# Layer-0 FFN weights: transposed layout, both picks by row gathers through DRAM, rounding by conversion on VectorE

### What is the reference?

```python
def _int4_block_qdq(w):                       # blocks of 16 along the last axis
    s = max(max(abs(wb)) / 7.0, 1e-8)
    return round(clip(wb / s, -8.0, 7.0)) * s

def _quant_w(w, reorder_index, select_num):   # columns picked, then quantised
    wr = w[:, reorder_index]
    ...
    return _int4_block_qdq(wq)

def _L0_ffn_ref(x, w_gate, w_up, w_down, ri_in, ri_mid):   # x 1024 x 512
    A, g = _quant_act(x2, ri_in, 128)         # columns of x picked by ri_in
    Wg, Wu = _quant_w(w_gate, ri_in, 128), _quant_w(w_up, ri_in, 128)   # 1376 x 512
    h = silu(A @ Wg.T * g) * (A @ Wu.T * g)
    Am, gm = _quant_act(h, ri_mid, 128)       # columns of h picked by ri_mid
    return Am @ _quant_w(w_down, ri_mid, 128).T * gm                    # 512 x 1376
```

### What was edited?

The host lays gate and up out transposed, in two column halves each, so that the pick by ri_in is a gather of rows. A unit is turned once, its block maxima, scales and the product that is rounded (VectorE writes it as int32) follow on VectorE for two or three units at a time, ScalarE turns the integers into floats, GpSimd multiplies by the scales, and the rows are stored to DRAM. The pick by ri_mid is a second gather, of those rows, through two buffers. The low parts of gate and up come from TensorE, which subtracts the high part in PSUM, and ScalarE. Down units are placed before, between and after gate and up. `pick`, which x still needs, is made in the next block.

```diff
+    for m, name in enumerate(("L0_ffn_w_gate", "L0_ffn_w_up")):
+        for h, part in enumerate(np.split(get(name).T, [HALF * P], 1)):      # HALF = 6
+            inputs[f"w_in{m}{h}"] = part
...
-        NR, NV, NQ, NS = 3, 3, 2, 2
+        NV, NG, NS, PER = 4, 2, 2, 3
...
+        units = down(0) + up(0) + up(1) + down(1) + down(2)
+        for count in (2, 2, 3, 3, 3, 2, 3, 3, 3, 2, 2, 2, 2, 2):
+            groups.append(range(at, at + count))
...
+        outs = {2: [0, 1], 3: [2, 3], 8: ["g0", "g1", "g2"], 9: ["g3", "g4", "g5"], 10: ["g6", "g7", "g8"],
+                11: [26, 27, "g9", "g10"], 12: [28, 29, "u0", "u1"], 13: [30, 31, "u2", "u3"]}
+        tail = [32, 33] + [f"u{i}" for i in range(4, len(IT))]
...
+                def store_up(n):                                             # SyncE
+                    sp.wait_ge(S["up_ready"], ups_before(n) + 1)
+                    sp.dma_start(w_up[m][r:r + rows], V[0:rows, n % NV]).then_inc(up_stored[n % NV], 16)
...
+                def gather_in(m, h):                                         # GpSimd
+                    for k in range(KC):
+                        pool.indirect_dma_start(wT[:, k, cols[h]], None, t[f"w_in{m}{h}"],
+                                                bass.IndirectOffsetOnAxis(ap=idx_in[:, k:k + 1], axis=0))\
+                            .then_inc(wT_gathered[h], 16)
...
+                def gather_out(j):
+                    if at >= NG:
+                        pool.wait_ge(S["out_psum"], number[tiles[at - NG]] + 1)
+                    if i == 0:
+                        ...                                                  # all of this matrix stored
+                    pool.indirect_dma_start(G[0:rows, at % NG], None, w_up[m],
+                                            bass.IndirectOffsetOnAxis(ap=idx[0:rows, i:i + 1], axis=0))\
+                        .then_inc(G_gathered[at % NG], 16)
+                for i in range(4):
+                    gather_down(i)
+                gather_in(0, 0)
+                gather_in(0, 1)
+                for i in range(4, len(IT)):
+                    gather_down(i)
+                for n in up_units(0):
+                    scale(n)
+                    if n == first[0] + HALF - 1:
+                        gather_in(1, 0)
+                gather_in(1, 1)
+                for i, n in enumerate(up_units(1)):
+                    scale(n)
+                    if i >= 2:
+                        gather_out(f"g{i - 2}")
+                for i in range(len(IT) - 2, len(IT)):
+                    gather_out(f"g{i}")
+                for i in range(len(IT)):
+                    gather_out(f"u{i}")
...
+                def subtract_hi(j):                                          # TensorE
+                    pe.matmul(bank_out(j)[:, :, 0:rows], minus[:], W[m][0][:, :, r:r + rows], start=False, stop=True,
+                              skip_group_check=True).then_inc(S["rest_psum"], 1)
...
+                def as_float(n):                                             # ScalarE
+                    act.activation(v, v.bitcast(I32), ACT.Copy).then_inc(S["as_float"], 1)
...
-                def clip(n):                                                 # VectorE
-                    dve.tensor_scalar(v, v, INT4_MAX, -INT4_MAX - 1, ALU.min, ALU.max)
+                        dve.tensor_tensor(blocks(v.bitcast(I32)), blocks(bank_w(n)[0:rows, 0:width_of(n)]),
+                                          bcast(rs[0:rows, u, i, 0:nb], BLK), ALU.mult).then_inc(S["scaled"], 1)
...
 def ffn0_gather_x(...)
+                sp.dma_start(ri[:], t["L0_ffn_ri_in"].partition_broadcast(P)).then_inc(S["ri_loaded"], 16)
...
+                dve.wait_ge(S["ri_loaded"], 16)
+                dve.tensor_copy(rif[:], ri[:]).then_inc(S["as_float"], 1)
+                for k in range(KC):
+                    dve.tensor_scalar(pick[:, k], rif[:], pidf[:, k:k + 1], None, ALU.is_equal).then_inc(S["pick_ready"], 1)
```

More of the change, by code:

```diff
@@ L55, in program @@
         keep = sb_in_stack(nc, whole)
+        w_up = [nc.dram_tensor(f"w_{n}_quantized", (I0, D), F32, kind="Internal").ap() for n in ("gate", "up")]
         w_down = nc.dram_tensor("w_down_quantized", (I0, D), F32, kind="Internal").ap()
@@ L767, in ffn0_prepare_weights @@
         S = {n: sem("p_" + n) for n in names.split()}
[L768 to L781, removed]
+        wT_gathered = [sem(f"p_wT_gathered{h}") for h in range(2)]
+        down_gathered = [sem(f"p_down_gathered{c}") for c in range(len(IC))]
+        up_stored = [sem(f"p_up_stored{q}") for q in range(NV)]
+        G_gathered = [sem(f"p_G_gathered{q}") for q in range(NG)]
@@ new lines, in ffn0_prepare_weights @@
+        down_stored = [sem(f"p_down_stored{q}") for q in range(NS)]
+        down = lambda c: [("down", r, c) for r in range(0, D, P)]
+        up = lambda m: [("up", m, i) for i in range(len(IT))]
+        units = down(0) + up(0) + up(1) + down(1) + down(2)
+        groups, at = [], 0
+        for count in (2, 2, 3, 3, 3, 2, 3, 3, 3, 2, 2, 2, 2, 2):
+            groups.append(range(at, at + count))
+            at += count
+        group_of = {n: s for s, ns in enumerate(groups) for n in ns}
+        is_up = lambda n: units[n][0] == "up"
@@ new lines, in ffn0_prepare_weights @@
+        rows_of = lambda n: IT[units[n][2]][1] if is_up(n) else P
+        width_of = lambda n: D if is_up(n) else IC[units[n][2]][1]
+        ups_before = lambda n: sum(is_up(i) for i in range(n))
+        downs_before = lambda n: n - ups_before(n)
+        up_units = lambda m: range(first[m], first[m] + len(IT))
+        first = {m: units.index(("up", m, 0)) for m in range(2)}
+        outs = {2: [0, 1], 3: [2, 3], 8: ["g0", "g1", "g2"], 9: ["g3", "g4", "g5"], 10: ["g6", "g7", "g8"],
+                11: [26, 27, "g9", "g10"], 12: [28, 29, "u0", "u1"], 13: [30, 31, "u2", "u3"]}
@@ new lines, in ffn0_prepare_weights @@
+        tail = [32, 33] + [f"u{i}" for i in range(4, len(IT))]
+        jobs = [j for s in sorted(outs) for j in outs[s]] + tail
+        number = {j: i for i, j in enumerate(jobs)}
+        tile_of = lambda j: ("gu".index(j[0]), int(j[1:]))
+        tiles = [j for j in jobs if isinstance(j, str)]
+        tiles_to = lambda j: sum(isinstance(i, str) for i in jobs[:number[j] + 1])
+        downs_out = [j for j in jobs if not isinstance(j, str)]
+        slices = lambda c: [(m - IC[c][0], m // P, w) for m, w in IT if IC[c][0] <= m < IC[c][0] + IC[c][1]]
@@ L788, in _ @@
                 sp.dma_start(idx[0:I0 - full * P, full:full + 1], t["ri_mid_rest"]).then_inc(S["idx_loaded"], 16)
[L789 to L798, removed]
-                    if rest:
-                        sp.dma_start(w_down[c + whole * P:c + width, r:r + P],
-                                     out[0:rest, n % NS, whole * P:(whole + 1) * P]).then_inc(stored[n % NS], 16)
-                    count[n % NS] += 2 if rest else 1
+                sp.dma_start(idx_in[:], t["ri_in_columns"]).then_inc(S["idx_loaded"], 16)
@@ new lines, in store_up, with store_down @@
+                def store_up(n):
+                    _, m, i = units[n]
+                    r, rows = IT[i]
+                    sp.wait_ge(S["up_ready"], ups_before(n) + 1)
+                    sp.dma_start(w_up[m][r:r + rows], V[0:rows, n % NV]).then_inc(up_stored[n % NV], 16)
+                def store_down(n):
+                    _, r, c = units[n]
+                    q = downs_out.index(n) % NS
+                    whole, rest = IC[c][1] // P, IC[c][1] % P
+                    start = IC[c][0]
+                    sp.wait_ge(S["out_done"], number[n] + 1)
+                    sp.dma_start(w_down[start:start + whole * P, r:r + P].rearrange("(i p) d -> p i d", p=P),
+                                 out[:, q, 0:whole * P].rearrange("p (i d) -> p i d", d=P)).then_inc(down_stored[q], 16)
+                    if rest:
+                        sp.dma_start(w_down[start + whole * P:start + IC[c][1], r:r + P],
+                                     out[0:rest, q, whole * P:(whole + 1) * P]).then_inc(down_stored[q], 16)
@@ L803, in _ @@
+                for s, ns in enumerate(groups):
+                    for n in ns:
+                        if is_up(n):
+                            store_up(n)
+                    for j in outs.get(s, []):
+                        if not isinstance(j, str):
+                            store_down(j)
+                for j in tail:
+                    if not isinstance(j, str):
+                        store_down(j)
                 for q in range(NS):
-                    sp.wait_ge(stored[q], 16 * count[q])
+                    sp.wait_ge(down_stored[q], 16 * sum(2 if IC[units[n][2]][1] % P else 1 for n in downs_out[q::NS]))
@@ L838, in _, with gather_down @@
[L838 to L846, removed]
+                pool.wait_ge(S["idx_loaded"], 48)
+                def gather_down(i):
+                    w = IT[i][1]
```

(167 more changed lines are left out.)

152 lines of the change are left out of this document (46 added, 106 removed).

### What does the profiler show before the change?

One profiled execution on the slowest core, in us unless ns is written; L12 is line 12 of the kernel. 1 busy time (PEld: TensorE's weight loads), 2 busy tenths in 40 slices (PEclk: granted clock), 3 DMA queues, 4 the chain that ended last, 5 costly groups with the idle time before them and its releaser, 6 DMA issues. The chain is left out here.

```text
span 1391.6 us, 20448 instructions
## 1 busy us (share of the span) xinstructions
PE 1205.7 (87%) x7247; PEld 1043.9 (75%) x7247; DVE 1028.5 (74%) x1934; ACT 638.9 (46%) x1147; POOL 315.8 (23%) x278
## 2 busy tenths in 40 slices
PE   6799995896689981797489999999999999999858
PEld 5688884664468871565379998999989999999746
DVE  4577773998568869893468787887878788887744
ACT  4577772566211102332345555554645555554411
POOL 2566663764000000000402121121111112120012
PEclk9799997996789995999599999999999999999968
DMA  5000001422000002000210111010101111000011
GB/s 197 1 1 0 0 1 33 138 83 74 8 1 0 0 0 82 0 0 5 75 35 27 39 37 42 24 54 14 41 25 39 39 31 46 24 32 1 1 24 61
DMA packets 25782, 46.34 MB, mean 33 GB/s; under 512 B 2928, under 2 KB 9584, under 8 KB 25696
## 3 DMA queue, kind: packets, MB, share of 16 engines
q1 hardware_dynamic: 23104, 36.75, 8.5%
q0 software_dynamic: 2592, 8.46, 2.1%
HBM read 40.29 MB, written 4.92 MB: 32 GB/s over the span
## 5 line engine op out<-in xcount | busy, mean ns | idle before, releaser
L548 POOL TENSOR_TENSOR PTl<-PT,PTh 128x512 fp32r<-128x512 f32 x64 | 82.1, 1284 | 62.7 <-ACT PTh L476 62.7
L1853 DVE TENSOR_TENSOR QT1l<-T,QT1h 128x512 fp32r<-128x512 f32 x64 | 95.0, 1484 | 1.4 <-ACT QT1h L1783 1.4
L1825 ACT ACTIVATE ATh<-ps 128x512 fp32r<-128x512 f32 x64 | 38.3, 598 | 108.7 <-PE ps L1749 108.7
L1806 ACT ACTIVATE E<-ps 128x512 f32<-128x512 f32 x64 | 38.2, 598 | 101.9 <-PE ps L32 101.9
L1777 ACT ACTIVATE SW<-ps 64x512 f32<-64x512 f32 x128 | 75.9, 593 | 13.7 <-DVE T L1837 11.2
L30 PE MATMUL ps<-XTh,Wi0h 128*128 128x256 f32 x256 | 76.1, 297 | 2.5 <-PEq L1479 2.4
L1636 POOL TENSOR_TENSOR Wi1l<-stage,Wi1h 128x768 fp32r<-128x768 f32 x16 | 29.4, 1840 | 206.6 <-ACT Wi1h L1631 206.6
L30 PE MATMUL ps<-XTh,Wi1h 128*128 128x256 f32 x256 | 75.0, 293 | 0.0
L31 PE MATMUL ps<-XTl,Wi0h 128*128 128x256 f32 x256 | 73.4, 287 | 0.0
L32 PE MATMUL ps<-XTh,Wi0l 128*128 128x256 f32 x256 | 73.2, 286 | 0.0
L30 PE MATMUL ps<-V1h,Ph 128*128 128x130 f32 x256 | 68.2, 266 | 5.1 <-DVE Pl L1904 5.1
(11 more groups left out here) (352 smaller groups left out, 4275.8 us busy)
## 6 DMA issues: line engine op xcount, KB each, us to landing
stage<-in_Wqkv SPq DMA_DIRECT2D x32, 384.0 KB, 3.3
stage<-in_Wo SPq DMA_DIRECT2D x32, 256.0 KB, 2.5
wdrows<-w_down_quantized SPq DMA_DIRECT2D x1, 2560.0 KB, 9.8
ctx_in<-in_ctx SPq DMA_DIRECT2D x8, 256.0 KB, 5.1
X<-in_x SPq DMA_DIRECT2D x1, 2048.0 KB, 10.5
w_down_quantized<-H SPq DMA_DIRECT2D x8, 256.0 KB, 2.3
out_x<-X SPq DMA_DIRECT2D x8, 256.0 KB, 2.0
wq_in<-in_L_xattn_Wq SPq DMA_DIRECT2D x1, 1024.0 KB, 12.6
```

Source lines behind the costliest of these rows:

```text
L548: pool.tensor_tensor(by_group(PTs[1], g), by_head(PT[:, g % 2]), by_group(PTs[0], g).bitcast(F32), ALU.subtract).then_inc(pt_lo, 1)
L1825: act.activation(AT[0][:, u], psA.rearrange("p (j n) -> p j n", j=J1), ACT.Copy).then_inc(S["at_hi"], 1)
L1853: dve.tensor_tensor(QT[1][:, at], T[:], QT[0][:, at].bitcast(F32), ALU.subtract)\
```

### How long did it take before?

| what | before |
| --- | --- |
| median time | 1391.73 us |
| profiled execution, its own time / span | 1393.37 us / 1391.6 us |
| busy over the span: PE, DVE, ACT, POOL | 1205.7, 1028.5, 638.9, 315.8 us |
| mean granted TensorE clock | 0.926 |
| gate and up, 289 to 323 us: busy PE, DVE, ACT, POOL | 28.23, 33.30, 23.03, 17.50 us of 34.00 |
| down units, 323 to 345 us: busy PE, DVE, ACT, POOL | 15.06, 18.32, 15.73, 9.86 us of 22.00 |
| first normalising operation of the next block | at 350.53 us |

### What was expected?

The prediction took GpSimd and a gather's round trip, no longer VectorE, to bound the preparing block: 0 us there plus 2.6 us for `pick` in the next block gave 1394.5 us, range 1386.5 to 1404.

### Did it help?

The edit cost 1.1% of the run time.

The kernel after takes 1407.5 us in the median of four runs (1406.75 to 1409.38), against 1392.79 us before in the same comparison: the ratio is 1.0106, 95% interval 1.009 to 1.0122, so it is slower by some 14.7 us. The profiled execution took 1406.94 us with a span of 1404.9 us.

What follows compares the result with a forecast made beforehand.

Steps and rivals of the forecast that it cites:

- VectorE would no longer set the end: Preparing block: VectorE falls from about 110 us to an estimated 65 us; GpSimd and a gather's round trip set the end.
- four operations of 0.67 us off each of 22 units: Preparing block: the change takes four of an up unit's seven wide operations off VectorE, about 0.67 us each.
- the round trip of a fetch over two buffers: Preparing block, 22 tiles: a buffer is free again about 5.0 us after its gather starts; ten such rounds are 50 us.
- 6 us of stalls: Preparing block: up's last eight scalings, integers waiting behind tiles on ScalarE, and down units on TensorE add some 6 us.
- the start of the first fetch of quantised rows: Preparing block, GpSimd: after 27 gathers (35 us) and 14 scalings (14 us), 49 us, it starts near 286 to 287 us.
- The 2.6 us for making `pick` in the next block: Next block: list landing, a cast and four comparisons of 0.43 us delay the first pick of x by about 2.6 us.
- The forecast of no change in the block: Preparing block: 344 us at best plus some 6 us, so it ends near 350 us, as before.
- The way to the faster side: Preparing block: no stalls and quicker landings end tiles at 343 us, block 7 us sooner, 1387 us; faster by over 0.3%: 0.2.

### Why was the prediction wrong, point by point?

The main cause of the longer time is the second pass of the quantised gate and up rows through DRAM, as it is built here. In a single run with the rows turned straight from SBUF, each group soon after it was made and without the pick by ri_mid, the preparing block took 102.2 us instead of 127.6 and the kernel 1383.65 us instead of 1407.5, which is 10 us below the kernel before. A large part of the loss lies in how the 22 tiles of 128 rows are handed on after the pass: with the pass kept, but four buffers for the fetched tiles instead of two and the low parts formed by VectorE again, the kernel took 1395.55 us; with ScalarE also converting the integers of the later rows of up ahead of its copies of tiles it took 1392.79 us, level with the kernel before (ratio 0.9997). The low parts are not part of the pass, so their share is not the price of the pass alone.

- That VectorE would no longer set the end was right. Its five groups of operations in the block sum to 21.4 + 21.3 + 8.7 + 8.6 + 7.0 = 67.0 us, 65 were forecast, and it is idle for the last 21 us of it. That the size fits is partly luck: four operations of 0.67 us off each of 22 units are 59 us, which would leave 51 of 110. In the profiles three wide ones leave such a unit, the two subtractions for low parts (14.8 and 14.9 us in the block before) and the pass that limits the range (0.45 us an operation).
- That the round trip of a fetch over two buffers, 5.0 us, would pace the tiles was right in kind and half of the matter. The tiles, from the first fetch of quantised rows to the block's end, took 67.3 us; four buffers alone brought that to 60.6 us and the kernel to 1403.96 us. The forecast counted the buffers and left out the two PSUM banks behind them: a bank waits for ScalarE's copy of a low part that TensorE makes only after it has turned the next tile. With the low parts on VectorE, which had time to spare, the tiles took 63.4 us and the kernel 1402.43 us, still with two buffers. It had put 57.5 us and 6 us of stalls, 63.5 us, for the stretch from the first fetch to the block's end, and 67.3 were measured. Ten tiles of up, from the first fetch to the last, took 24.8 us, 5.0 us for two as forecast, but two limits held them there at once; ten of gate took 30.3 us, 6.1 us for two.
- The step that failed most is the start of the first fetch of quantised rows. The forecast took it as the sum of what GpSimd issues before it, 27 gathers and 14 scalings, 49 us, which put it 52.5 us into the block, and put GpSimd's waits in between at nothing; it came at 60.2 us. GpSimd's own work was priced rightly, 48.5 us from its first gather (235.20) to the end of the 14th scaling (292.53) when two waits for ScalarE's integers are taken off; these waits, 5.2 and 3.7 us, are what it left out. One of them was a ring through SyncE's queue: with the finished down rows stored ahead of the gate rows it fell to 2.3 us, the first fetch came at 55.6 us and the kernel took 1404.46 us. The 7.7 us that this start was out are the largest part of the block's miss, the 3.8 us of the tiles the rest.
- The 2.6 us for making `pick` in the next block were right in kind and near in size, 2.2 us: the first pick of x comes 5.4 us after that block's start instead of 3.2, with TensorE waiting 2.80 us for it.
- The forecast of no change in the block, 350 us before and after, so rested on two errors in one direction, and 1407.5 us were measured where 1394.5 was the likeliest case and 1404 the range's end.
- The way to the faster side that the forecast named, quicker landings on emptier queues, had no ground: the DMA engines were busier, a share of 0.57 against 0.15 in the stretch from 289 to 323 us, and a fetch landed in 3.4 to 3.5 us.

What stays open: the other wait of GpSimd, 3.65 us, goes with VectorE's 9.1 us for buffers whose rows wait behind four gathers; it was read in the trace and not tried alone. Nor was the 2.3 us that the first wait still lasts with the down rows stored first.

### What carries over to other kernels?

Taking work off the engine that bounds a stage is worth only what the next chain allows, so price the new chain as a loop: for every buffer and every bank, the time from filling it to filling it again, over their number, and look for the slowest loop and not only the first one found. A pass through DRAM inside a stage shows its round trip when few tiles are in flight (four buffers instead of two were worth 5.0 us here), and what frees a tile should not be queued behind the next tile's arrival. In a queue that runs in order, put what is ready first: a store that waits for its rows holds up the finished ones behind it.

### What did the runs show of the hardware?

A small VectorE operation waited for GpSimd. The scale of a group, `tensor_scalar` over 128x96 from SBUF to SBUF, takes 0.21 us when GpSimd is free, and in the timeline of the kernel after it ends right behind GpSimd's three multiplications, which end at 292.53 us:

```profile
267.13 0.21 DVE L1035 TENSOR_SCALAR p_sc<-p_bm 128x96 f32<-128x96 f32 x1
...
289.44 3.09 POOL L869 TENSOR_TENSOR p_V<-p_V,p_sc 128x512 f32<-128x512 f32 x3
289.82 2.78 DVE L1035 TENSOR_SCALAR p_sc<-p_bm 128x96 f32<-128x96 f32 x1
```

The 14 such operations took 8.6 us in the kernel after and 13.4 us in the run without the DRAM pass, and it counts as busy time, not as a wait. The Trainium skill, page "SBUF — State Buffer", section "Who interferes with whom", says that VectorE and GpSimd share a pair of ports under an exclusive lock and that `tensor_scalar` is among the operations that can ask for it. The trace agrees, and shows more: VectorE waited to the end of three GpSimd instructions in a row, 2.78 us, and not only for the one under way, about 1.06 us; so did the one of 2.35 us that started at 260.24 us beside three scalings that ended at 262.52. The program also makes this operation wait for scalings, but for those of two groups earlier, and the last of these had ended at 284.54 us, so that is not what held it at 289.82 us. No run here tried it alone.

The rows came back from DRAM as slowly as the weights did: a fetch of 128 rows of 2 KB landed 3.4 us (gate) and 3.5 us (up) after its issue in the median, against 3.4 and 3.3 us for the weights before; the DMA engines were busier than before, not emptier. The windows row of 289 to 323 us in the kernel before is this (the last but one number is the DMA share, 0.15; it is 0.57 after):

```profile
289.00:323.00 34.00, 28.23 (x147) 20.86 (x145) 33.30 (x78) 23.03 (x41) 17.50 (x17) 0.91 0.15 45
```

The Trainium skill, page "DMA: Bandwidth & Descriptors", section "Anatomy of one DMA — SWDGE (gpsimd) path", gives a fixed cost of about 2.0 us and 436 GB/s, which for 256 KB is an estimate of 2.6 us; the measured 3.4 us decides here.

A less busy TensorE was also a slower one. In the stretch from 289 to 323 us its busy time fell from 28.23 to 17.88 us and the mean granted clock from 0.91 to 0.61, between its levels of 1.2 GHz (0.5) and 2.4 GHz (1.0) and nearer the lower. In the kernel after the four transposes of a tile took 1.09 us where the granted clock was 0.50 (296 to 298 us) and 0.63 to 0.66 us where it was 1.00 (332 to 345 us). So a turn in the round trip of a tile was about 0.46 us dearer at the lower level; no run was made for what that costs the block.
